# The adapter's sums over the values' two parts: from SBUF into free columns of their PSUM bank

**Trace summary.** One profiled execution on the slowest core, in us unless ns is written; L12 is line 12 of the kernel. 1 busy time (PEld: TensorE's weight loads), 2 busy tenths in 40 slices (PEclk: granted clock), 3 DMA queues, 4 the chain that ended last, 5 costly groups with the idle time before them and its releaser, 6 DMA issues. The chain is left out here.

```text
span 1360.8 us, 38532 instructions
## 1 busy us (share of the span) xinstructions
PE 1255.5 (92%) x16252; PEld 1057.3 (78%) x16252; DVE 983.0 (72%) x1798; ACT 781.0 (57%) x1420; POOL 808.6 (59%) x865
## 2 busy tenths in 40 slices
PE   6989888867999999999889999999999999999598
PEld 4767666645989998999767888888888888887488
DVE  6787888845877777777557867676777777776476
ACT  3566666634656665666446656565665656554365
POOL 2577877656545554555525666565665656566555
PEclk9898998957999999999979999999999999999899
DMA  6111100002000000000010000000010000000000
GB/s 134 28 29 34 49 26 2 1 23 49 2 2 2 3 2 2 2 2 2 2 42 7 2 8 2 8 2 8 2 49 2 2 2 2 2 2 2 14 16 25
DMA packets 31988, 20.33 MB, mean 15 GB/s; under 512 B 21415, under 2 KB 30347, under 8 KB 31819
## 3 DMA queue, kind: packets, MB, share of 16 engines
q1 hardware_dynamic: 31819, 17.88, 5.2%
HBM read 16.56 MB, written 1.31 MB: 13 GB/s over the span
## 5 line engine op out<-in xcount | busy, mean ns | idle before, releaser
L530 POOL TENSOR_TENSOR cross_probs_l<-cross_probs 128x1024 f16<-128x1024 f32 x160 | 302.6, 1894 | 54.5 <-ACT cross_probs L614 54.5
L614 ACT ACTIVATE cross_probs<-cross_score 128x1024 f32<-128x1024 f32 x160 | 164.0, 1025 | 189.0 <-PE cross_score L844 189.0
L698 DVE TENSOR_REDUCE cross_top<-cross_max 128x2 f32<-128x1024 f32 x160 | 195.8, 1224 | 63.2 <-PE cross_max L818 63.2
L1613 POOL TENSOR_TENSOR ad_probs_l<-ad_probs 128x1024 f16<-128x1024 f32 x64 | 120.9, 1893 | 76.5 <-ACT ad_probs L1687 76.1
L530 POOL TENSOR_TENSOR self_probs_l<-self_probs 128x1024 f16<-128x1024 f32 x80 | 151.4, 1892 | 1.2 <-ACT self_probs L614 1.2
L864 PEld LDWEIGHTS cross_pv<-cross_v_h,cross_probs 128*128 128x128 bf16 x1280 | 116.4, 98 | 38.0 <-issue 26.8
L614 ACT ACTIVATE self_probs<-self_score 128x1024 f32<-128x1024 f32 x80 | 82.0, 1025 | 110.8 <-PE self_score L844 110.7
L864 PE MATMUL cross_pv<-cross_v_h,cross_probs 128*128 128x65 bf16 x1280 | 134.5, 195 | 6.1 <-POOL cross_probs_l L530 5.3
L865 PE MATMUL cross_pv<-cross_v_l,cross_probs 128*128 128x64 f16 x1280 | 133.2, 194 | 0.0
L866 PE MATMUL cross_pv<-cross_v_h,cross_probs_l 128*128 128x65 bf16 x1280 | 132.8, 193 | 0.0
L844 PE MATMUL cross_score<-cross_qk_h 64*128 64x256 f32 x640 | 120.4, 373 | 0.0
(11 more groups left out here) (436 smaller groups left out, 4649.3 us busy)
## 6 DMA issues: line engine op xcount, KB each, us to landing
ad_ctx_rows<-in_ctx SPq DMA_DIRECT2D x8, 192.0 KB, 2.8
cross_ctx_rows<-in_ctx SPq DMA_DIRECT2D x8, 192.0 KB, 2.6
sw_raw<-in_L_xattn_wq SPq DMA_DIRECT2D x2, 640.0 KB, 6.3
sw_raw<-in_L_xattn_wk SPq DMA_DIRECT2D x2, 640.0 KB, 4.3
sw_raw<-in_L_xattn_wv SPq DMA_DIRECT2D x2, 640.0 KB, 4.2
cw_raw<-in_L_xattn_wq SPq DMA_DIRECT2D x2, 640.0 KB, 5.3
lr_raw<-in_L_xattn_w_ff SPq DMA_DIRECT2D x2, 640.0 KB
out<-x_rows SPq DMA_DIRECT2D x8, 160.0 KB, 1.9
```

Of the source, the lines that this page charges most:

```text
L530: nc.gpsimd.tensor_tensor(probs_l[:, n % PR, :, :].rearrange("p j k -> p (j k)"), whole, whole.bitcast(BF16)[:, 1::2], ALU.subtract).then_ ...
L614: nc.scalar.activation(probs[:, n % PR, :, :].rearrange("p j k -> p (j k)"), score_bank[:, :], ACT.Exp, scale=SCALE).then_inc(exped, 1)
L698: nc.vector.reduce_max(out, scores, AX.X).then_inc(max_read, 1)
L1613: nc.gpsimd.tensor_tensor(probs_l[:, n % PR, :, :].rearrange("p j k -> p (j k)"), whole, whole.bitcast(BF16)[:, 1::2], ALU.subtract).then_ ...
```

**Old kernel.**

| | before |
|---|---|
| median of the runs | 1,356.89 us |
| time of the profiled execution, and its span | 1,362.66 us, 1,360.8 us |
| mean granted clock of TensorE | 0.954 |
| busy over the span: TensorE, VectorE, ScalarE, GpSimd | 1,255.5, 983.0, 781.0, 808.6 us |
| busy from 55 to 296 us (241 us): TensorE, VectorE, ScalarE, GpSimd | 204.6, 196.5, 149.4, 175.3 us |
| granted clock from 55 to 296 us | 0.88 |

**Reference program.**

```python
def _mha(q, k, v, heads):                       # softmax(q k^T / sqrt(d)) v, per head
    ...
    scores = einsum("bhqd,bhkd->bhqk", qh, kh) * d ** -0.5
    return einsum("bhqk,bhkd->bhqd", softmax(scores), vh)

def adapter(x, ctx):                            # 8 heads of 20, x: 8 x 256 x 160, ctx: 8 x 512 x 96
    enc, ca = ctx[:, :508], ctx[:, 508:]        # 508 keys, 4 tokens
    hs = _mha(x @ Wq, enc @ Wk, enc @ Wv, 8)                     # "pairs": two heads at a time
    ca_q1 = einsum("btc,th->bch", ca, Wq_ca)[:, indices, :]
    ca_hs1 = _mha(ca_q1, x, x, 8)                                # "tokens": 96 queries, 256 keys
    ca_hs2 = _mha(ca_hs1 @ Wq, ca @ Wk_ca, ca @ Wv_ca, 8)
    return (hs + ca_hs2) @ Wout + b_out + x

def block(x, ctx):                              # 20 heads of 64, width 640 in the feed-forward part
    x = cross_attention(layer_norm(x), layer_norm(x), ...) + x
    x = cross_attention(layer_norm(x), ctx, ...) + x
    return geglu_ff(layer_norm(x), ...) + x

out = block(adapter(x, ctx), ctx)
```

**Patch.** The sums over the two parts no longer have SBUF tensors of their own. They are written to columns of the PSUM bank that holds the parts: columns 164 to 243 of the pairs' bank (4 groups of 41 columns lie ahead), and columns 328 to 487 of the tokens' bank (8 groups ahead). The multiply reads the sum from there, and the reciprocal from SBUF as before. The operations, their order and the semaphores stay.

```diff
         recip = sb("recip", [P, 4], F32)
-        whole_v = sb("whole_v", [P, 4, AD], F32)
...
         recip_q = sb("recip_q", [CDIM, AH], F32)
-        whole_q = sb("whole_q", [CDIM, AH, AD], F32)
...
                 elif what == "qw":
                     dve.wait_ge(filled, order.filled(key))
+                    whole_q = bank_[0:CDIM, AH * AW:AH * (AW + AD)].rearrange("p (h d) -> p h d", d=AD)
                     sums = bank_[0:CDIM, 0:AH * AW].rearrange("p (h d) -> p h d", d=AW)
                     nc.vector.reciprocal(recip_q[:, :], sums[:, :, 2 * AD]).then_inc(recip_q_ready, 1)
-                    nc.vector.reduce_sum(whole_q[:, :, :], sums[:, :, 0:2 * AD].rearrange("p h (part d) -> p h d part", part=2),
+                    nc.vector.reduce_sum(whole_q, sums[:, :, 0:2 * AD].rearrange("p h (part d) -> p h d part", part=2),
                                          AX.X).then_inc(recip_q_ready, 1)
                     dve.wait_ge(recip_q_ready, b * 2 + 2)
-                    nc.vector.tensor_tensor(hs1[:, :].rearrange("p (h d) -> p h d", d=AD), whole_q[:, :, :],
+                    nc.vector.tensor_tensor(hs1[:, :].rearrange("p (h d) -> p h d", d=AD), whole_q,
                                             recip_q[:, :, None].to_broadcast([CDIM, AH, AD]), ALU.mult).then_inc(emptied, 1)
...
                 if (p := pair(g, WEIGH)) is not None:
                     dve.wait_ge(pv_done, p + 1)
+                    whole_v = pv_bank[:, 4 * AW:4 * (AW + AD)]
                     groups = pv_bank[:, 0:4 * AW].rearrange("p (g d) -> p g d", d=AW)
                     nc.vector.reciprocal(recip[:, :], groups[:, :, 2 * AD]).then_inc(recip_ready, 1)
-                    nc.vector.reduce_sum(whole_v[:, :, :], groups[:, :, 0:2 * AD].rearrange("p g (part d) -> p g d part", part=2),
+                    nc.vector.reduce_sum(whole_v.rearrange("p (g d) -> p g d", d=AD), groups[:, :, 0:2 * AD].rearrange("p g (part d) -> p g d part", part=2),
                                          AX.X).then_inc(recip_ready, 1)
                     dve.wait_ge(recip_ready, p * 2 + 2)
...
-                    nc.vector.tensor_tensor(out, whole_v[:, :, :].rearrange("p (h t) d -> p h t d", h=2),
+                    nc.vector.tensor_tensor(out, whole_v.rearrange("p (h t d) -> p h t d", h=2, t=QT),
                                             recip[:, :].rearrange("p (h t) -> p h t", h=2)[:, :, :, None].to_broadcast([P, 2, QT, AD]),
                                             ALU.mult).then_inc(attn_ready, 1)
```

**Predicted.** The prediction took the adapter's loop of VectorE, TensorE and ScalarE as the bound. Of 11.2 + 3.9 = 15.1 us of VectorE's time saved, two thirds, 10 us, reach the end: 1,347 us, range 1,338 to 1,357 us.

**Effect.** New time over old: 0.987, so faster.

The changed kernel takes 1,343.84 us, the median of four runs (1,341.07 to 1,346.55), against 1,359.7 us for the kernel before (1,356.14 to 1,364.06, four runs). The ratio is 0.987 with a 95% interval of 0.983 to 0.991: faster by 1.3%.

The account below looks back on a forecast made before the run.

Parts of the forecast that it names:

- The multiply would run at its shortest time, 15.1 us less for VectorE: Adapter's attention: with one SBUF input the multiplies run at their shortest, saving 11.2 us (pairs) and 3.9 us (tokens).
- The reductions, now into PSUM: The reductions that feed the multiplies write PSUM instead of SBUF, at about the same price.
- The 313 ns: Mean time of a VectorE multiply with one PSUM and one SBUF input, over twice as many elements, as the prediction read it.
- GpSimd's conversions of the probabilities as the holder: In the adapter's attention, GpSimd's SBUF reads in conversions of 1,893 ns each, 113 us in all, hold up the multiplies.
- I take two thirds, 10 us: Share of the 15.1 us of VectorE's freed time in the adapter that was to reach the kernel's end.
- 11.7 us of TensorE's: Time that TensorE's matmuls wait for exactly these multiplies in the adapter: 4.3 + 3.8 + 3.6 us.
- VectorE's slack: In the adapter's loop, some of the freed time is absorbed where VectorE waits for ScalarE; no separate size given.
- Nothing changes after the adapter: The part of the kernel behind the adapter was to keep its time.
- the likeliest class: A time within 1% of before, chance 0.67; faster by over 1% had 0.27, slower by over 1% 0.06.
- The way to the other side: Adapter's loop gains nothing: dearer PSUM reads, hold-ups at other two-input operations; 40 longer reductions and multiplies add 4 us: 1,361 us.

**Why the prediction was right, and where it was off.**

**The main cause.** VectorE's multiply of the sum by the reciprocal read two SBUF tensors, and was held until a GpSimd operation that had begun ahead of it ended; with one of the two in PSUM it isn't held. In the trace its mean went from 592 to 241 ns for 32 pairs and from 804 to 321 ns for 8 batches of tokens, 15.0 us of VectorE's time, and the kernel from 1,359.7 to 1,343.84 us. It is the number of inputs in SBUF that counts: with the sums left in SBUF and the reciprocals put into PSUM instead, the multiplies took 239 and 316 ns and the kernel 1,343.85 us. The Trainium skill, "SBUF — State Buffer", section "Who interferes with whom", states that a VectorE instruction with two SBUF inputs contends with a GpSimd instruction that reads SBUF, and that one with at most one SBUF input, outside the two-port modes, does not. The traces agree: 22 of 40 multiplies were held with two SBUF inputs; with one, 22 of 40 again started while a GpSimd operation ran, and none was held.

**The multiply would run at its shortest time, 15.1 us less for VectorE: right.** 241 and 321 ns were forecast as 241 and 320, and the sum measured 15.0 us. The reductions, now into PSUM, were to cost about the same: 300 ns instead of 290, and 444 instead of 434. The 313 ns that the prediction leant on belong to an addition with one input in PSUM, not to a multiply; the reading held all the same.

**GpSimd's conversions of the probabilities as the holder: right in kind, too narrow.** Of the 18 held multiplies of pairs only five ended behind the 1.89 us conversion that the prediction named. Nine ended behind the 1.47 us conversion of the tokens' probabilities and four behind GpSimd's addition of the bias to x; two of the four held multiplies of tokens, those of 1.89 us, ended behind a split of the next stage's weights that lasts 2.9 us. So it isn't these conversions as such; four kinds of GpSimd operations held the multiplies. That the longest multiply lasted as long as one conversion (1,889 against 1,893 ns), which the prediction took as a sign, was chance.

**"I take two thirds, 10 us": the term that was mis-sized.** It is the step from VectorE's time to the end, and it measured 15.9 us (1,359.7 to 1,343.84). That the forecast of 1,347 us is only 3.2 us off is in part luck: it was counted down from 1,356.89 us, 2.8 us below what the kernel before measured in the end. The prediction looked at waits, 11.7 us of TensorE's, and at VectorE's slack. For VectorE's time as such that was fair, even generous: 13.8 us of it, added back evenly by doing each reduction twice, cost 7.1 us. But hold-ups came in stops of up to 1.6 us, not evenly. Where 11.8 us came back as eight operations of 1.48 us, the kernel took 10.6 us longer (the adapter's stage in the trace 13.9 us); where 15.2 us came back as 32 of 0.47 us, 9.3 us (9.9 us). The traces show what follows a long stop: TensorE idles behind it, its granted clock goes to 0.50 (once at each of the six long operations that lay between 65 and 250 us, within 1.5 us of its end), and its matmuls then hold VectorE and ScalarE back. Over the adapter's stage the clock was 0.88 before and is 0.96 after, and TensorE's busy time for the same matmuls fell from 203.1 to 188.4 us, 14.8 of the 21.4 us that the stage lost. VectorE's idle time ahead of the query and key projections fell from 14.8 to 5.6 us. Nothing in the diff touches the matmuls or these projections. The prediction left the clock out of its sum and used it for nothing. That the clock accounts for the whole of the difference was not isolated.

**"Nothing changes after the adapter": nearly.** From the first multiply to the last the adapter is 21.4 us shorter in the trace (239.5 to 218.1 us), the span 16.3 us. The first multiply starts 2.8 us later (58.6 against 55.8 us), and the stretch behind the last is 2.3 us longer (1,067.8 against 1,065.5 us). The clock of the first 55 us was 0.90 against 0.97, but that doesn't explain the later start: among the traces of the six other kernels the first multiply starts at 58.0 to 62.4 us, at 62.4 with a clock of 1.00. With one trace of the kernel before, whether its earlier start is chance stays open.

**The range held, the likeliest class did not.** 1,343.84 us lies within 1,338 to 1,357 us, but the ratio of 0.987 is a gain of over 1%, to which the prediction gave 0.27. The interval reaches 0.991, so the gain lies close to that border.

**The way to the other side** was that a PSUM read behind a PSUM write costs more, and that VectorE meets the same hold-ups at its other two-input operations, 4 us in all. The first does not show: multiplies from PSUM are as short as the shortest from SBUF, and 40 reductions that are 10 ns longer make 0.4 us. The second shows only slightly: another multiply of two SBUF tensors, of the tokens' second softmax, went from 2.7 to 3.2 us in all.

**What to carry to other kernels.**

A VectorE operation of fixed shape whose duration spreads, with its longest times as long as GpSimd's operations, may be one that is held; look whether a GpSimd operation runs through its long cases and whether both its inputs lie in SBUF; if they do, put either one into free columns of a PSUM bank that it holds anyway. Price the gain by how the lost time comes: here stops of up to 1.6 us cost about their length by the kernel's time (10.6 us for 11.8, 15.9 for 15.1) and 1.2 to 1.4 times their length in the stages of single traces, while the same kind of time in pieces under half a us cost half to two thirds. Read the granted clock behind each long wait of TensorE before taking a share of the freed time.

**What the runs showed of the hardware.**

- A held multiply ends 0.1 us (128 x 80) or 0.18 us (96 x 160) behind the GpSimd operation, which is less than the 0.24 or 0.32 us that it takes alone: 241 ns became up to 1,468, and 320 up to 1,998. GpSimd's conversions show no price of their own for it: 1,893 ns in the trace before, 1,895 after.
- It made hardly any difference in the multiply's time which input came from PSUM (241 and 321 ns with the sum there, 239 and 316 with the reciprocal). The reductions into PSUM took 10 ns more than into SBUF (300 against 290, 444 against 434), but a second one into SBUF right behind them took 312 and 476, so the target is not all that sets their time.
- A multiply of two SBUF tensors that was left as it was, of the tokens' second softmax (96 x 32), still averages 400 ns after the change: all eight end 0.04 us behind a GpSimd operation that was running. The one that met none, in the trace before, took 186 ns.
